# Two-layer GATv2 and GAT: the second node stage by four tiles and by pairs, and the first gathers of each edge stage earlier

## The chip, the core and the metric

One core of a Trainium2 chip runs the kernel. The time is device microseconds from start to end of one execution; of the kernel before, three executions were measured (median 3928.65 us, from 3922.63 to 3933.15). Engines: TensorE (PE, and PEld for its weight loads), VectorE (DVE), ScalarE (ACT), GpSimd (POOL) and SyncE (SP), which issues the plain DMAs. Each engine works off its own instructions in order and meets the others at semaphores.

## The reference

A graph of 6250 nodes with 256 features and 100,000 edges, sorted by destination. Two attention layers, then a third of another kind, with residual and layer norm:

```python
def gatv2(x, src, dst, Wl, Wr, att, b):           # 4 heads of 64
    xl, xr = x @ Wl, x @ Wr
    e = leaky_relu(xl[src] + xr[dst], 0.2)
    logits = sum(e * att, per head)
    alpha = softmax of logits over the edges of each dst
    return segment_sum(xl[src] * alpha, dst) + b

h = elu(gatv2(x, src + loops, dst + loops, Wl1, Wr1, att1, b1))
h = gatv2(h, src + loops, dst + loops, Wl2, Wr2, att2, b2)
x = layernorm(x + h)
# 8 heads of 32: Wh = x @ W; e = leaky_relu(Wh[src].a1 + Wh[dst].a2)
x = layernorm(x + gat8(x, src, dst, W, a))
```

## The kernel before

The nodes are 49 tiles of 128. The program alternates node stages and edge stages: node stage 0 (to 136 us), edge stage 0, node stage 1 (1272 to 1461), edge stage 1, node stage 2 (2596 to 2731), edge stage 2, and a last node stage from 3841 on. A node stage makes the table of `xl` rows that the next edge stage gathers from, and an array of rows z (`z_dram`) of own rows' sums. An edge stage takes the edges in chunks of 128, 16 chunks a group, 52 groups. GpSimd gathers the source rows of a chunk from the table by an indirect DMA (L743, `gathered<-table,idx`), TensorE and ScalarE make the logits, VectorE weights the rows (L1602, `gathered` times its factor) and TensorE sums them per destination (L1177) into `pS`, which VectorE adds to `acc_mem`.

The second node stage (l = 1) does for each tile t: SyncE loads the tile's own rows from the first table (L510); VectorE combines them with the tile's sums: own rows times a weight (L1420), sums times a weight (L1421), their sum (L1423); GpSimd adds the bias (L696); ScalarE takes the exponent (L801), VectorE makes the elu of it (L1453, L1455); TensorE turns the tile (L1032, into `pZ`), ScalarE copies it to SBUF (L829); TensorE makes the products with Wl and Wr (L1045 and L1049, eight weight loads) into two halves of `pS`. The result for Wr is kept as three parts in bf16, `x`: ScalarE copies part 0 (L859; L858 copies xr itself), TensorE subtracts it from PSUM (L1055), ScalarE copies part 1 (L863), TensorE subtracts it (L1060), ScalarE copies part 2 (L867). ScalarE copies the Wl result to `xls` (L845), GpSimd adds xr to it (L702), and SyncE stores both (L535 into the table, L539 into z).

The order of this work is written by `tiles(engine, (part, lag), ..., ring)`: in step s the engine issues each part for tile s minus its lag, in the order listed; a ring of two or four is the number of buffers that the steps go round. For l = 1 the calls are

```python
tiles(sp, (load, 0), (store, 5), (store_z, 6), ring=4)
tiles(pool, (biased, 0), (clear, 0), (self_sum, 4), ring=4)
tiles(act, (merge, 0), (part0, 3), (turned, 2), (products, 3), (part1, 3), (exponent, 0), (part2, 3))
tiles(pe, (rest1, 3), (products, 2), (rest2, 3), (turn_h, 1))
tiles(dve, (combine, 0), (elu, 1))
```

After a node stage GpSimd waits until everything is stored and `G`, whose memory the node stage shares with the gathered rows, is free; then it enters the loop of gathers, where the group's row numbers (`idx`) and target numbers (`DT`) come from SyncE's queue.

Of the kernel before, what the change touches and what calls it, by code (L numbers as in the profile page):

```python
# [17 lines left out]
P = 128  # L18
GI = 16
# [3 lines left out]
D = 256  # L23
# [31 lines left out]
def gnn_program(nc, x, src, dst, wl1, wr1, att1, b1, wl2, wr2, att2, b2, w_gat, a_gat, out):  # L55
# [19 lines left out]
    with ExitStack() as ctx:  # L75
# [72 lines left out]
        bias = sb("bias", [P, D])  # L148
        minus_b = in_g(P // 2).bitcast(BF16)
# [3 lines left out]
        g_at[0] -= 4 * D  # L153
        res8 = in_g(8, D)
        g_at[0] -= 4 * D
        own8 = in_g(8, ROW)
        g_at[0] -= 8 * ROW
        own = in_g(4, ROW)
        r1 = in_g(2, D)
        g_at[0] += 3 * D  # L160
        zs = res
        att_pos = attb[:, 1, :]
        tmp = in_g(4, D)
        hbuf = in_g(4, D)
        ex = in_g(2, D)
        nd = in_g(6, 4 * TILES)
        small = in_g(32, 8)
        small = small.rearrange("p (s b) k -> p s b k", s=4)
# [7 lines left out]
        pM = psum("pM", [P, 512])  # L176
        pX, pR = pS[:, 0:2], pS[:, 2:4]
        pSum = [pS[:, 2, 0:D], pS[:, 3, 0:D], pL[:, 0:D], pM[:, 0:D],
# [51 lines left out]
        own_in = [sem(f"own_in{b}") for b in range(2)]  # L230
# [19 lines left out]
        p1_ready = sem("p1_ready")  # L250
        sub1_done = sem("sub1_done")
# [177 lines left out]

        def heads_first(row):  # L430

            return row.rearrange("o (a h k) -> o h k a", a=Q, h=8)[:, 0:4]
# [27 lines left out]
        def _(sp):  # L460
# [38 lines left out]

            def node_loads(l):  # L500

                def load(t, b, h):
# [41 lines left out]

                if l == 2:
                    tiles(sp, (load, 0), (load_res, 4), (store, 12), (keep, 10), ring=8)
                elif l == 3:
                    tiles(sp, (load, 0), (store, 11), ring=8)
                elif l == 0:
                    tiles(sp, (load, 0), (store, 6), (store_z, 7), ring=4, apart=APART)  # L550
                else:
                    tiles(sp, (load, 0), (store, 5), (store_z, 6), ring=4)
# [4 lines left out]
            def group_loads(l):  # L557
                H = heads(l)

                def body(gh, b):  # L560
                    G1 = gh * 2 + (b + l * NG)
                    k0 = (gh * 2 + b) * GI
                    if not (static(G1) and G1 < 2):
                        sp.wait_ge(dt_free, 1)
                        take(sp, (dt_free, 1))
                    sp.dma_start(idx[:, b, :], idx_dram[bass.ds(gh * 2 + b, 1)].rearrange("o p i -> p (o i)")).then_inc(idx_in[b], 16)
                    sp.dma_start(DT[:, b, :], rel_dram[bass.ds(k0, GI), :].rearrange("k e -> (k e)").partition_broadcast(P)).then_inc(relb_in[b], 16)
# [56 lines left out]
            sp.wait_ge(pre_rel, 16)  # L624
            sp.wait_ge(pre_flag, 64)
            sp.wait_ge(pre_idx, 16)
# [14 lines left out]
        def _(pool):  # L641
# [21 lines left out]
            def node_pool(l):  # L663
# [30 lines left out]
                def biased(t, b, h):  # L694
                    pool.wait_ge(acc_read, t + 1)
                    nc.gpsimd.tensor_tensor(tmp[:, b % 2, :], tmp[:, b % 2, :], bias[:], ALU.add).then_inc(o_ready, 1)  # L696

                def self_sum(t, b, h):
                    pool.wait_ge(p0_ready, t + 1)
# [10 lines left out]
                elif l == 1:  # L710
                    tiles(pool, (biased, 0), (clear, 0), (self_sum, 4), ring=4)
                else:
                    tiles(pool, (clear, 0))

# [3 lines left out]
                if l < 2:  # L718
                    for b in range(4):
                        pool.wait_ge(z_stored[b], 16 * QUARTER[b] * (l + 1))  # L720
                if l == 1:
                    pool.wait_ge(sub2_done, TILES)
                if l > 0:
                    pool.wait_ge(h_ready, l * TILES)
                if l == 2:
                    for b in range(4):
                        pool.wait_ge(hx_stored[b], 16 * QUARTER[b])

                for b in range(2):
                    pool.wait_ge(stored[b], 16 * HALF[b] * (l + 1))  # L730

            def gathers(l):
# [24 lines left out]
        def _(act):  # L757
# [38 lines left out]
            def node_act(l):  # L796
                def exponent(t, b, h):
                    act.wait_ge(o_ready, t + 1)
                    if not (static(t) and t < 2):
                        act.wait_ge(h_ready, t - 1)  # L800
                    nc.scalar.activation(ex[:, b, :], tmp[:, b, :], ACT.Exp).then_inc(elu_exp, 1)  # L801
# [22 lines left out]
                def turned(t, b, h):  # L824
                    b, h = by_two(b, h) if l == 2 else (b, h)
# [5 lines left out]
                def products(t, b, h):  # L831
                    T = t + l * TILES
                    b, h = by_two(b, h) if l == 2 else (b, h)
# [20 lines left out]
                def part0(t, b, h):  # L854
# [3 lines left out]
                    nc.scalar.activation(xr[:, b, :], pR[:, b, 0:D], ACT.Copy)  # L858
                    nc.scalar.activation(part(t, 0), pR[:, b, 0:D], ACT.Copy).then_inc(p0_ready, 1)  # L859

                def part1(t, b, h):
                    act.wait_ge(sub1_done, t + 1)
                    nc.scalar.activation(part(t, 1), pR[:, b, 0:D], ACT.Copy).then_inc(p1_ready, 1)  # L863

                def part2(t, b, h):
                    act.wait_ge(sub2_done, t + 1)
                    nc.scalar.activation(part(t, 2), pR[:, b, 0:D], ACT.Copy).then_inc(xr_ready, 1)  # L867

                def merge(t, b, h):

                    late = EARLY - 1 if l == 1 else EARLY - 2
# [9 lines left out]
                elif l == 1:  # L881
                    tiles(act, (merge, 0), (part0, 3), (turned, 2), (products, 3), (part1, 3), (exponent, 0), (part2, 3))
# [5 lines left out]
            def edge_act(l):  # L888
# [11 lines left out]
                def body(gh, b, first, second, late):  # L900
                    c = 1 - b
                    for i in range(GI):
# [17 lines left out]
                        if second and i == 9:  # L920
                            act.wait_ge(fx_spread, up(fx_spread))
                            nc.scalar.activation(resc[:, 0:H], pM[:, 264:264 + H], ACT.Identity, scale=first_row[:, 0:1],
# [36 lines left out]
        def _(pe):  # L959
# [36 lines left out]
            def node_pe(l):  # L996
# [38 lines left out]
                def products(t, b, h):  # L1035
                    T = t + l * TILES
                    b = b % 2
# [3 lines left out]
                    if l < 2 and not (l == 0 and static(t) and t < 2):  # L1041
                        pe.wait_ge(xr_ready, T - 1)
                    width = 272 if l == 2 else D + 4
# [3 lines left out]
                    if l < 2:  # L1047
                        for q in range(2):
                            mm = nc.tensor.matmul(pR[:, b, 0:D], hT[:, b, q * P:(q + 1) * P], W[:, q, D + 4:2 * D + 4],  # L1049
# [3 lines left out]
                def rest1(t, b, h):  # L1053
                    pe.wait_ge(p0_ready, t + 1)
                    nc.tensor.matmul(pR[:, b, 0:D], minus_b, part(t, 0), start=False, stop=True,  # L1055
                                     skip_group_check=True).then_inc(sub1_done, 1)

                def rest2(t, b, h):
                    pe.wait_ge(p1_ready, t + 1)
                    nc.tensor.matmul(pR[:, b, 0:D], minus_b, part(t, 1), start=False, stop=True,  # L1060
# [4 lines left out]
                elif l == 1:  # L1065
                    tiles(pe, (rest1, 3), (products, 2), (rest2, 3), (turn_h, 1))
# [126 lines left out]
        def _(dve):  # L1193
# [133 lines left out]
            def node_dve(l):  # L1327
# [46 lines left out]
                def combine(t, b, h):  # L1374
                    merged(t, b, h)
                    if static(t) and t == EARLY - 1:
                        denominators(slice(EARLY, TILES), 1)

                def merged_two(t, b, h):
# [13 lines left out]
                    if not (static(t) and t < 4):  # L1393
# [336 lines left out]
```

## Time and profile before

| | before |
|---|---|
| median of 3 (us) | 3928.65 |
| range | 3922.63 to 3933.15 |
| profiled execution, its time | 3925.32 |
| its span | 3923.5 |
| TensorE busy | 3502.7 (89%) |
| VectorE busy | 3289.8 (84%) |
| ScalarE busy | 1275.1 (32%) |
| GpSimd busy | 2686.1 (68%) |

The shares are of the whole span. The three edge stages make up most of it, the second node stage 189 us, so what happens in that stage has to be read from stretches of the trace. In the trace's views an operation is named by its line, its engine and `out<-in`; `gathered` is the memory `G`, which the node stages also use for hT, tmp, ex, the own rows and others, so that many operations read `gathered<-gathered`.

### The profile page before, as it was taken

The page shows a single profiled execution, that of the slowest core. Times are in us where ns is not written, and L with a number is a line of the kernel's source. Part 1 is how long each engine was busy: PE and PEld are TensorE (multiplying, and loading weights), DVE is VectorE, ACT ScalarE, POOL GpSimd, SP SyncE. Part 2 cuts the span into 40 slices and gives each one's busy share as a digit, 9 for nine tenths or more (in the row PEclk, how much of TensorE's full clock was granted, in tenths as well). Part 3 has the DMA queues.
Part 4 walks back from the last instruction along what each step waited for, and adds up shares of the span by engine and source line. Part 5 has one row for each costly group of instructions (what it writes and reads, how often), then busy time and mean ns, then how long its engine had stood idle before and what let it go on. Part 6 is the DMA issues. An engine that isn't in the chain of part 4 may idle for free. (4 is left out here: it accounts for less than half of the span.)

```text
span 3923.5 us, 115394 instructions
## 1 busy us (share of the span) xinstructions
PE 3502.7 (89%) x30761; PEld 2578.2 (66%) x30762; DVE 3289.8 (84%) x9995; ACT 1275.1 (32%) x4307; POOL 2686.1 (68%) x2910
## 2 busy tenths in 40 slices
PE   8799999999998669999999999978687888878876
PEld 6677777777776547777777777756454555545544
DVE  6588888888888756889889888886688888888887
ACT  5433333333332553333333333324111111111113
POOL 4577777777774557777777777723777777777760
PEclk9999999999999999999999999989789999899989
DMA  6555454454553335545545545436555555555544
GB/s 172 168 142 143 137 145 141 138 144 140 138 143 81 102 112 146 144 139 142 142 137 143 142 139 143 136 107 191 137 145 142 140 144 143 141 141 145 144 121 131
DMA packets 321784, 546.79 MB, mean 139 GB/s; under 512 B 115678, under 2 KB 207496, under 8 KB 321688
## 3 DMA queue, kind: packets, MB, share of 16 engines
q0 software_dynamic: 120320, 338.39, 31.6%
q1 hardware_dynamic: 190432, 203.65, 17.3%
q10 hardware_dynamic: 10936, 3.62, 0.4%
q8 instruction: 41, 0.67, 0.1%
q14 instruction: 55, 0.45, 0.0%
HBM read 497.10 MB, written 48.31 MB: 139 GB/s over the span
## 5 line engine op out<-in xcount | busy, mean ns | idle before, releaser
L743 POOL DMA_INDIRECT gathered<-table,idx x2496 | 2476.2, 992 | 811.0 <-issue 560.6
L1177 PE MATMUL pS<-gathered,Dm 128*128 128x264 f32 x4992 | 1690.2, 422 | 104.6 <-DVE Dm L1580 54.9
L1565 DVE TENSOR_TENSOR acc_mem<-acc_mem,pS 128x264 f32 x2496 | 1044.8, 419 | 164.3 <-PE pS L1177 115.7
L1116 PE MATMUL pZ<-DT,x 128*128 128x128 bf16 x9984 | 1089.8, 221 | 17.2 <-DVE DT L1525 13.6
L1116 PEld LDWEIGHTS pZ<-DT,x 128*128 x9984 | 874.9, 99 | 326.5 <-issue 52.8
L926 ACT ACTIVATE reluT<-pZ 128x256 f32<-128x256 f32 x1664 | 638.7, 384 | 1129.2 <-PE pZ L1122 1037.9
L1177 PEld LDWEIGHTS pS<-gathered,Dm 128*128 128x128 f32 x4992 | 798.2, 201 | 236.2 <-DVE gathered L1602 105.8
L1122 PE MATMUL pZ<-ident,gathered 128*128 128x128 f32 x3328 | 935.2, 281 | 12.3 <-DMA gathered<-table,idx 12.0
L1602 DVE TENSOR_TENSOR gathered<-gathered 128x256 f32<-128x256 f32 x2496 | 938.0, 415 | 1.9 <-ACT gathered L918 1.0
L1580 DVE TENSOR_TENSOR Dm<-pS,rel_items 128x256 f32<-128x256 f32 x1239 | 514.2, 415 | 0.0
L1122 PEld LDWEIGHTS pZ<-ident,gathered 128*128 128x128 f32 x3328 | 471.3, 142 | 16.7 <-DMA gathered<-table,idx 15.1
L1108 PEld LDWEIGHTS pL<-DT,x 128*128 x2496 | 236.1, 105 | 217.4 <-issue 117.1
L1108 PE MATMUL pL<-DT,x 128*128 128x128 bf16 x2496 | 324.2, 236 | 37.5 <-ACT first_row L912 28.5
L1130 PE MATMUL pL<-reluT,attpad 128*32 128x128 f32 x6656 | 268.5, 279 | 0.1
L1130 PEld LDWEIGHTS pL<-reluT,attpad 128*32 128x32 f32 x6656 | 156.7, 109 | 51.0 <-ACT reluT L926 0.9
L1045 PE MATMUL pS<-W,gathered 128*128 128x260 f32 (+1 forms) x588 | 168.7, 410 | 18.3 <-ACT gathered L829 16.0
L1616 DVE TENSOR_TENSOR_SCAN F<-flags,cT 128x128 f32<-128x128 f32 x156 | 67.3, 431 | 127.3 <-ACT cT L911 125.5
L894 ACT ACTIVATE lin<-gathered 128x128 f32<-128x128 f32 x52 | 21.7, 418 | 446.6 <-DMA gathered<-table,idx 446.6
L1525 DVE TENSOR_SCALAR DT<-DT,iota_part 128x2048 bf16<-128x2048 bf16 x156 | 116.3, 745 | 25.7 <-DMA DT<-rel_dram 25.6
L1045 PEld LDWEIGHTS pS<-W,gathered 128*128 128x128 f32 x588 | 102.5, 193 | 53.0 <-ACT gathered L829 29.6
L1145 PE MATMUL pL<-ident,lin 128*128 128x128 f32 x156 | 53.0, 339 | 78.5 <-ACT lin L894 78.5
L696 POOL TENSOR_TENSOR gathered<-gathered,bias 128x256 f32<-128x256 f32 x49 | 35.8, 730 | 116.9 <-DVE gathered L1423 116.9
(238 smaller groups left out, 3157.6 us busy)
## 6 DMA issues: line engine op xcount, KB each, us to landing
DT<-rel_dram SPq DMA_DIRECT2D x156, 512.0 KB
gathered<-table,idx POOLq DMA_INDIRECT x2496
table<-xls SPq DMA_DIRECT2D x147, 132.0 KB, 1.9
flags<-flag_dram SPq DMA_DIRECT2D x416, 32.0 KB
flags<-flag_dram SPq DMA_DIRECT2D x52, 256.0 KB
gathered<-table SPq DMA_DIRECT2D x98, 132.0 KB, 2.1
gathered<-in_x SPq DMA_DIRECT2D x98, 128.0 KB, 2.2
z_dram<-gathered SPq DMA_DIRECT2D x98, 128.0 KB, 1.8
```

Of the source, the lines that this page charges most:

```text
L743: nc.gpsimd.indirect_dma_start(out=G[:, b, i, :], out_offset=None, in_=tab[l], in_offset=bass.IndirectOffsetOnAxis(ap=idx[:, b, i:i + 1], ...
L926: nc.scalar.activation(relu_slot(i), z_slot(i), ACT.Relu).then_inc(relu_done, 1)
L1045: mm = nc.tensor.matmul(pX[:, b, 0:width], hT[:, b, q * P:(q + 1) * P], W[:, q, 0:width], start=(q == 0), stop=(q == 1))
L1108: mm = nc.tensor.matmul(pL[:, 0:P], s3[:, bass.ds(tk[i], 1), s, GI - 1 - i:9 * GI - 1 - i].rearrange("p o c -> p (o c)"), moving, start=(i ...
L1116: mm = nc.tensor.matmul(z_slot(i)[:, half], x3[:, bass.ds(tk[i], 1), s, half].rearrange("p o c -> p (o c)"), moving, start=(s == 0), stop= ...
L1122: mm = nc.tensor.matmul(z_slot(i)[:, half], G[:, b, i, half], ident[:], is_transpose=True, start=False, stop=True)
L1130: nc.tensor.matmul(pL[a * (P // Q):(a + 1) * (P // Q), 0:P], attpad[:, q, ATT0 - k:ATT0 - k + P // Q], relu_slot(Q * k + a)[:, q * P:(q + ...
L1177: nc.tensor.matmul(pS[:, i % 4, 0:ROW], Dm[:, i % 8, :], G[:, at[0], at[1], :], start=True, stop=True).then_inc(seg_done, 1)
L1525: v.tensor_scalar(DT[:, b, :], DT[:, b, :], iota_part[:, 0:1], None, ALU.is_equal).then_inc(dt_ready, 1)
L1565: link(v.tensor_tensor(acc_at(n), acc_at(n), pS[:, n % 4, 0:ROW], ALU.add))
L1580: ins = v.tensor_tensor(Dm[:, 2 * p % 8:2 * p % 8 + 2, :], numbers.unsqueeze(1).to_broadcast([P, 2, P]), rel.unsqueeze(2).to_broadcast([P, ...
L1602: ins = v.tensor_tensor(gv, gv, row[:, D:D + H].unsqueeze(2).to_broadcast([P, H, D // H]), ALU.mult)
```

## The change

It has three parts. First, the second node stage is put in another order. TensorE's result for Wr goes to four PSUM banks in turn (`later_pR`) in place of two halves, its four parts stand at lags 0 to 3, and ScalarE's at lags 0 to 6. VectorE's combination (`merged_two`, now also for l = 1) and elu, the bias on GpSimd and the exponent take two tiles in one instruction. The loaded rows have four buffers in place of two. SyncE's parts and lags stay, but for two that act at the last tile alone.

```diff
-                    tiles(act, (merge, 0), (part0, 3), (turned, 2), (products, 3), (part1, 3), (exponent, 0), (part2, 3))
+                    tiles(act, (merge, 0), (exponent, 0), (turned, 2), (part0, 4), (products, 4), (part1, 5), (part2, 6), ring=4)
...
-                    tiles(pe, (rest1, 3), (products, 2), (rest2, 3), (turn_h, 1))
+                    tiles(pe, (turn_h, 0), (products, 1), (rest1, 2), (rest2, 3), ring=4)
...
-                    tiles(dve, (combine, 0), (elu, 1))
+                    tiles(dve, (merged_two, 0), (elu, 2), ring=4)
...
-                    tiles(pool, (biased, 0), (clear, 0), (self_sum, 4), ring=4)
+                    tiles(pool, (biased, 0), (clear, 0), (self_sum, 5), ring=4)
...
-                    tiles(sp, (load, 0), (store, 5), (store_z, 6), ring=4)
+                    tiles(sp, (load, 0), (ahead, 0), (store, 5), (targets, 5), (store_z, 6), ring=4)
...
-                        if not (static(t) and t < 2):
-                            sp.wait_ge(acc_read, t - 1)
-                        sp.dma_start(own[:, b % 2, :], tab[0][rows(t), :]).then_inc(own_in[b % 2], 16)
+                        if not (static(t) and t < 4):
+                            sp.wait_ge(acc_read, t - 3)
+                        sp.dma_start(own[:, b, :], tab[0][rows(t), :]).then_inc(own_in[b], 16)
```

Second, at each switch to an edge stage the row numbers and the first target numbers are asked for at the last tile, and the first group of gathers stands ahead of the loop and waits for the table stores alone; the other waits come ahead of the second group.

```diff
+                def ahead(t, b, h):
+                    if static(t) and t == TILES - 1:
...
+                        for k in range(2):
+                            row_numbers(l, 0, k)
...
+                body(0, 0)
+                second_half_free(l)
+                body(0, 1)
                 pool.addr_align(256, max_nops=0)
-                with pool.Fori(0, NG // 2) as j:
+                with pool.Fori(1, NG // 2) as j:
```

Third, in the last edge stage the factors of the weighting and of the rescaling are read from PSUM; ScalarE writes the factors there by an exponent of its own, beside the one into `G`.

```diff
-                                nc.scalar.activation(G[:, c, :, D:ROW], per_h(pM[:, P:2 * P], H), ACT.Exp).then_inc(ex_ready, 1)
+                                nc.scalar.activation(G[:, c, :, D:ROW], per_h(pM[:, P:2 * P], H), ACT.Exp)
+                                nc.scalar.activation(factors[:], per_h(pM[:, P:2 * P], H), ACT.Exp).then_inc(ex_ready, 1)
...
-                                ins = v.tensor_tensor(gv, gv, row[:, D:D + H].unsqueeze(2).to_broadcast([P, H, D // H]), ALU.mult)
+                                of_row = factors[:, at[1] + k, :] if l == 2 else row[:, D:D + H]
+                                ins = v.tensor_tensor(gv, gv, of_row.unsqueeze(2).to_broadcast([P, H, D // H]), ALU.mult)
```

ScalarE in the second node stage before, one tile in the steady part (`x<-pS` parts 2, 0 and 1, `gathered<-pS` xr, `gathered<-pZ` the turned tile, the last row but one the exponent):

```order
L867 ACTIVATE x<-pS 128x256 [waits sub2_done]
L858 ACTIVATE gathered<-pS 128x256 [waits mm_done]
L859 ACTIVATE x<-pS 128x256
L829 ACTIVATE gathered<-pZ 128x256 [waits mm_done,h_turned]
L845 ACTIVATE xls<-pS 128x260 [waits stored1,mm_done]
L863 ACTIVATE x<-pS 128x256 [waits sub1_done]
L801 ACTIVATE gathered<-gathered 128x256 [waits h_ready,o_ready]
```

ScalarE after, one step of the same part, with the exponent of its pair (L839 the exponent, L867 the turned tile, L896 and L897 part 0 and xr, L883 xls, L901 and L905 parts 1 and 2):

```order
L839 ACTIVATE gathered<-gathered 128x512 [waits h_ready,o_ready]
L867 ACTIVATE gathered<-pZ 128x256 [waits mm_done,h_turned]
L896 ACTIVATE x<-pS 128x256 [waits self_z,mm_done]
L897 ACTIVATE gathered<-pS 128x256
L883 ACTIVATE xls<-pS 128x260 [waits self_z,stored0,mm_done]
L901 ACTIVATE x<-pM 128x256 [waits sub1_done]
L905 ACTIVATE x<-pL 128x256 [waits sub2_done]
```

Before, one exponent and three parts of one and the same tile stand in each step; after, there is one exponent for two tiles, the parts of one step belong to three tiles, and the copy to xls has moved from lag 3 to lag 4, behind the exponent of a later pair.

VectorE in the same stage before, a tile's combination, an elu, and the first operation of the next tile:

```order
L1420 TENSOR_TENSOR gathered<-gathered 128x256 [waits own_in1]
L1421 TENSOR_TENSOR gathered<-acc_mem,gathered 128x256
L1423 TENSOR_TENSOR gathered<-gathered 128x256 [waits node_step]
L1453 TENSOR_SCALAR gathered<-gathered 128x256 [waits elu_exp]
L1455 SCALAR_TENSOR_TENSOR gathered<-gathered 128x256 [waits elu_step]
L1420 TENSOR_TENSOR gathered<-gathered 128x256 [waits own_in0,h_ready]
```

VectorE after, a pair's combination, the elu of the pair before it:

```order
L1441 TENSOR_TENSOR gathered<-gathered 128x2x256 [waits h_in1,h_in0,h_ready]
L1442 TENSOR_TENSOR gathered<-acc_mem,gathered 128x512
L1444 TENSOR_TENSOR gathered<-gathered 128x512 [waits node_step]
L1479 TENSOR_SCALAR gathered<-gathered 128x512 [waits elu_exp]
L1481 SCALAR_TENSOR_TENSOR gathered<-gathered 128x512 [waits elu_step]
```

Each operation now takes a pair, a combination waits for two loads, and the elu is that of the pair before, not of the tile before.

SyncE's rows in the steady part of this stage are those of before: load, table store, z store, step by step.

## Rows read from the trace of the kernel before

**Rows 1.** Stretches: bounds, length, busy PE, PEld, DVE, ACT, POOL, clock, DMA, GB/s.

```profile
1272.00:1282.00 10.00, 4.51 (x12) 3.27 (x12) 9.04 (x21) 1.63 (x4) 5.38 (x12) 0.50 0.18 46
1302.00:1452.00 150.00, 104.98 (x495) 77.10 (x493) 98.05 (x204) 91.26 (x288) 83.24 (x165) 1.00 0.35 108
2900.00:3700.00 800.00, 644.08 (x3428) 407.50 (x3429) 706.52 (x2196) 101.45 (x425) 611.68 (x618) 0.91 0.52 142
```

**Rows 2.** Groups of 1302 to 1452: busy, mean ns, then idle before and releaser.

```profile
L867 ACT ACTIVATE x<-pS 128x256 f32 (+1 forms) x42 | 16.1, 384 | 59.1 <-PE pS L1060 59.1
...
L1055 PE MATMUL pS<-x,gathered 128*128 (+1 forms) x41 | 11.5, 281 | 43.3 <-ACT x L859 43.3
```

**Rows 3.** Timeline of node stage 1: start, us, engine, line, operation, shape, [idle before].

```profile
1427.56 0.39 ACT L829 ACTIVATE gathered<-pZ 128x256 f32<-128x256 f32 x1
...
1427.82 0.41 ACT L845 ACTIVATE xls<-pS 128x260 f32<-128x260 f32 x1
...
1428.13 0.73 POOL L696 TENSOR_TENSOR gathered<-gathered,bias 128x256 f32<-128x256 f32 x1 [1.73 <-DVE gathered L1423]
...
1428.19 1.11 PE L1045 MATMUL pS<-W,gathered 128*128 128x260 f32 x4
...
1429.53 0.83 DVE L1455 SCALAR_TENSOR_TENSOR gathered<-gathered 128x256 f32<-128x256 f32 x1
1429.56 0.35 SPq L510 DMA_DIRECT2D gathered<-table  x1
...
1430.01 0.27 PE L1060 MATMUL pS<-x,gathered 128*128 x1
...
1430.12 0.38 PE L1032 MATMUL pZ<-ident,gathered 128*128 128x128 f32 x2
...
1430.62 0.43 DVE L1420 TENSOR_TENSOR gathered<-gathered 128x256 f32<-128x256 f32 x1 [0.26 <-DVE gathered L1455]
...
1431.22 0.40 ACT L829 ACTIVATE gathered<-pZ 128x256 f32<-128x256 f32 x1
...
1432.71 0.29 DVE L1453 TENSOR_SCALAR gathered<-gathered 128x256 f32<-128x256 f32 x1 [0.87 <-ACT gathered L801]
...
1433.03 0.51 DVE L1455 SCALAR_TENSOR_TENSOR gathered<-gathered 128x256 f32<-128x256 f32 x1
...
1433.69 0.71 DVE L1420 TENSOR_TENSOR gathered<-gathered 128x256 f32<-128x256 f32 x1 [0.15 <-DVE gathered L1455]
```

**Rows 4.** Timeline of node stage 2: VectorE on a pair (first of three operations).

```profile
2643.22 0.69 DVE L1402 TENSOR_TENSOR gathered<-gathered 128x512 f32<-128x512 f32 x1
```

**Rows 5.** Timeline of the start of node stage 1: products on TensorE.

```profile
1278.15 2.10 PE L1045 MATMUL pS<-W,gathered 128*128 128x260 f32 x4 [0.47 <-ACT gathered L829]
```

**Rows 6.** Page, part 6: DMA issues, KB each, median us from issue to landing.

```profile
table<-xls SPq DMA_DIRECT2D x147, 132.0 KB, 1.9
...
gathered<-table SPq DMA_DIRECT2D x98, 132.0 KB, 2.1
```

**Rows 7.** Timelines at the second and third switch: table stores, first gather.

```profile
1460.05 0.33 SPq L535 DMA_DIRECT2D table<-xls  x1
...
1464.26 0.98 POOL L743 DMA_INDIRECT gathered<-table,idx  x1 [3.38 <-POOLq L374]
...
2727.20 2.34 SPq L535 DMA_DIRECT2D table<-xls  x2
...
2736.26 1.33 POOL L743 DMA_INDIRECT gathered<-table,idx  x1 [18.90 <-POOLq L374]
```

**Rows 8.** Gathers in the last edge stage: group of 2900 to 3700, and timeline.

```profile
L743 POOL DMA_INDIRECT gathered<-table,idx x618 | 612.4, 991 | 188.6 <-issue 175.2 <-POOLq L374 13.4
...
3302.37 0.75 DVE L1602 TENSOR_TENSOR gathered<-gathered 128x256 f32<-128x256 f32 x2
...
3302.53 1.08 POOL L743 DMA_INDIRECT gathered<-table,idx  x1 [0.30 <-issue]
...
3303.91 0.95 POOL L743 DMA_INDIRECT gathered<-table,idx  x1 [0.30 <-issue]
```

More of the change, by code:

```diff
@@ L229, in gnn_program @@
         h_in = [sem(f"h_in{b}") for b in range(4)]
-        own_in = [sem(f"own_in{b}") for b in range(2)]
+        own_in = h_in
         z_stored = [sem(f"z_stored{b}") for b in range(4)]
@@ L498, in rows, with row_numbers, target_numbers @@
                 return bass.ds(t * P, P)
+            def row_numbers(l, gh, b):
+                if not (static(gh) and l == 0 and gh == 0):
+                    sp.wait_ge(dt_free, 1)
+                    take(sp, (dt_free, 1))
+                sp.dma_start(idx[:, b, :], idx_dram[bass.ds(gh * 2 + b, 1)].rearrange("o p i -> p (o i)")).then_inc(idx_in[b], 16)
+            def target_numbers(gh, b):
+                k0 = (gh * 2 + b) * GI
+                sp.dma_start(DT[:, b, :], rel_dram[bass.ds(k0, GI), :].rearrange("k e -> (k e)").partition_broadcast(P)).then_inc(relb_in[b], 16)
             def node_loads(l):
@@ L543, in keep, with targets @@
                     sp.dma_start(hx_dram[rows(t), :], hbuf[:, b % 4, :]).then_inc(hx_stored[b % 4], 16)
+                def ahead(t, b, h):
+                    if static(t) and t == TILES - 1:
+                        if l == 0:
+                            sp.wait_ge(pre_idx, 16)
+                        for k in range(2):
+                            row_numbers(l, 0, k)
+                def targets(t, b, h):
+                    if static(t) and t == TILES - 1:
+                        if l == 0:
+                            sp.wait_ge(pre_rel, 16)
+                        target_numbers(0, 0)
                 if l == 2:
-                    tiles(sp, (load, 0), (load_res, 4), (store, 12), (keep, 10), ring=8)
+                    tiles(sp, (load, 0), (ahead, 0), (load_res, 4), (store, 12), (targets, 12), (keep, 10), ring=8)
                 elif l == 3:
@@ L549, in node_loads @@
                 elif l == 0:
-                    tiles(sp, (load, 0), (store, 6), (store_z, 7), ring=4, apart=APART)
+                    tiles(sp, (load, 0), (ahead, 0), (store, 6), (targets, 6), (store_z, 7), ring=4, apart=APART)
                 else:
-                    tiles(sp, (load, 0), (store, 5), (store_z, 6), ring=4)
+                    tiles(sp, (load, 0), (ahead, 0), (store, 5), (targets, 5), (store_z, 6), ring=4)
                 if l == 3:
@@ L562, in body @@
                     k0 = (gh * 2 + b) * GI
[L563 to L567, printed above, removed]
+                    if not (static(gh) and gh == 0):
+                        row_numbers(l, gh, b)
+                    if not (static(gh) and gh == 0 and b == 0):
+                        target_numbers(gh, b)
                     if not (static(G1) and G1 < 2):
@@ L797, in exponent @@
                 def exponent(t, b, h):
[L798 to L801, printed above, removed]
+                    if b % 2:
+                        return
+                    n = pair(t)
+                    act.wait_ge(o_ready, t + n)
+                    if not (static(t) and t < 4):
+                        act.wait_ge(h_ready, t - 4 + n)
+                    nc.scalar.activation(ex[:, b:b + n, :], tmp[:, b:b + n, :], ACT.Exp).then_inc(elu_exp, n)
                 def normal(t, b, h):
@@ L1040, in products @@
                         pe.wait_ge(xls_ready, T - 1)
[L1041 removed]
+                    if l == 0 and not (static(t) and t < 2):
                         pe.wait_ge(xr_ready, T - 1)
+                    if l == 1 and not (static(t) and t < 4):
+                        pe.wait_ge(xr_ready, T - 3)
                     width = 272 if l == 2 else D + 4
@@ L1392, in merged_two @@
                     num = acc[:, bass.ds(t, n), 0:D]
-                    if not (static(t) and t < 4):
+                    if l > 1 and not (static(t) and t < 4):
                         dve.wait_ge(sum_ready, t + ((l - 2) * TILES - 4 + n))
+                    if l == 1 and not (static(t) and t < 4):
+                        dve.wait_ge(h_ready, t - 4 + n)
                     if l == 3:
```

131 lines of the change are left out of this document (60 added, 71 removed).

## Prediction

> **What bounds the kernel now.** I read the summary of stretches first, then the groups of instructions of the second node stage, then its timeline tile by tile, then the order of each engine before and after. The summary of stretches [rows 1] says that nothing in the second node stage (1272 to 1461 us) is saturated: in its steady part of 150 us TensorE works 105, VectorE 98, ScalarE 91 and GpSimd 83. The groups [rows 2] say what all that idle time is: TensorE stands 43.3 us for ScalarE's first copy (L859) ahead of L1055, and ScalarE stands 59.1 us for L1060 ahead of L867. The two hand one tile back and forth and neither has another tile to go on with. The timeline [rows 3] gives the period: L829 starts at 1427.56 and again at 1431.22, so 3.66 us a tile. SyncE's queue has slack there: a row of the first table is asked for at 1429.56 (L510), lands about 2.1 us later [rows 6], and VectorE uses it at 1433.69 (L1420): 2.0 us to spare.
>
> In the third edge stage another engine is the bound: GpSimd works 612 of 800 us, all 618 gathers, and 175.2 of its 188.6 idle us are issue [rows 1, 8].
>
> **The change, part by part. First, the node stage.** The edit does remove the hand-over: with four banks L1055 and L1060 take tiles whose copies were made a step before, and the 3.66 us would fall. But VectorE, the exponent and GpSimd's bias now go by pairs, and the copy to xls comes four steps after the exponent, while SyncE's order stays as it was: load of tile s, table store of s-5, store of z of s-6. I follow one pair, M meaning VectorE's three combining operations on tiles k and k+1, k even. M needs the load of k+1. That load stands in SyncE's queue behind the table store of tile k-5 (step k), which waits for ScalarE's copy of k-5 (L883 of after). On ScalarE that copy is issued in step k-1, behind the exponent of the pair k-2 (step k-2), which needs the bias on GpSimd, which needs M of the pair k-2. So M(k) cannot begin before M(k-2), its bias, its exponent, ScalarE's two steps behind that, a store, a load and its landing are all over. A fourth buffer for the loaded rows doesn't help, since the load isn't kept back by a buffer but by the queue. Before, the same loop ran over four tiles rather than two, with the 2.0 us to spare.
>
> The cycle, with zero at the end of M(k-2):
> - Bias on a pair. VectorE's operations take 0.43 us on one tile and 0.69 on two [rows 3, 4], so 1.6 times; L696 takes 0.73, so 1.2 (bounds 0.73 and 1.46), with hand-over 1.3. The exponent is one more operation of ScalarE, whose L829 takes 0.40 on a tile [rows 3], so 0.65 on two: 2.0.
> - Beside it VectorE does the elu of the pair k-4. On one tile its two operations take 0.29 and 0.51, the second in another tile 0.83 [rows 3]. On two tiles by the same 1.6, that is 1.3 to 1.8, and 2.1 if the first is stretched as the second is, which I take, as GpSimd's bias lies beside both.
> - TensorE turns tile k-4 (0.38): 2.5. Then the products of k-5 last 1.82 (L1045 1428.19 to L1060 1430.01), the two subtractions 0.11 each as L1060 to L1032 shows, and the turning of k-3 0.38: 4.9.
> - ScalarE copies what was turned, makes part 0 and the copy of xr, then xls: starts 0.27 apart, the last one 0.41 long [rows 3]: 6.15. What ScalarE has between the two turnings (about 1.9) is hidden under the products.
> - From the end of that copy to the issue of the load behind two stores: 1428.23 to 1429.56, 1.33: 7.5. Landing 2.1 [rows 6]: 9.6. M of a pair, three operations of 0.69 as the third stage has them [rows 4]: 2.1. So 11.7.
>
> That is at the full clock. TensorE would work about 4.8 of these 11.7 us. In the steady stretch it worked 0.70 of the time at a granted clock of 1.00; in the 10 us at the stage's start it worked 4.5 at a clock of 0.50 [rows 1], the lower of the two levels (1.2 and 2.4 GHz), and there the four instructions of L1045 took 2.10 us [rows 5] rather than 1.11 [rows 3], 1.9 times as long. At that level throughout, products (1.82) and two turnings (0.76) add 2.3: 14.0. The least is 10.6: elu at its shorter length (0.8) and a landing as short as the table store's 1.9. I take 12.8, half way from full to half clock, as the rows on either side lie equally near. Of the 49 tiles, 42 go by this cycle (the first few and the tail have no store ahead, or no load behind, and I put them equal): 21 x 12.8 = 269 against 42 x 3.66 = 154, **+115**. Bounds: +69 (10.6) and +140 (14.0).
>
> **Second, the switches.** The row numbers and first targets now come early and the first gathers wait for the table stores alone. At the second and third switch the last table store is issued at 1460.05 and about 2729.2 (the second of two, 2.34 us from 2727.20), the first gather at 1464.26 and 2736.26 [rows 7]. With 1.9 for the landing [rows 6] what can go is 2.3 and 5.2; the first switch I put at the larger of these, so 13 in all. The least is 3, if the gathers of the second half then stand for what the first no longer stands for. I take -9, as the rows put the end of the idle time down to GpSimd's own sequencer (L374), whose part may only come later.
>
> **Third, the third edge stage.** L1602 and the rescaling read their factor from PSUM; for that ScalarE writes a second exponent, 52 times. VectorE's work is not shorter for it. What can change is the gather beside it: 0.95 alone (3303.91), 1.08 beside L1602 (3302.53), 0.991 in the mean [rows 8]. If all came down to 0.95, 0.041 x 832 gathers = 34 us would go, as GpSimd is the bound there; most of the excess may come from other operations of VectorE with two inputs in SBUF, which stay. On the other side, an operation of ScalarE (0.27 us between starts, [rows 3]) stands ahead of the signal to VectorE: 52 x 0.27 = 14 if it lies on the path, and GpSimd's slots would come free later. ScalarE works 101 of 800 us [rows 1], so it is mostly hidden. I take **-15** (bounds -34 and +14).
> The Trainium skill, "SBUF — State Buffer", section "Who interferes with whom", says that an operation of VectorE with both inputs in SBUF takes only the read side of the port pair shared with GpSimd, and that building a gather's descriptors needs the write side (the page calls that inferred). By it this edit gives 0 and the time would be 15 us higher. The rows of 1.08 beside 0.95 speak against it, though one pair of rows is not much.
>
> The sum is 115 - 9 - 15 = +91. The profiled execution took 3925.3 (span 3923.5), which is 3 below the median of 3928.65; on the median it gives **4020**.
>
> **Rivals.**
> - *The cycle runs at the full clock*: 21 x 11.7 - 154 = +92, with the other two +68: 3997. For it: the clock was 1.00 with TensorE standing 43 us in this stage. Against it: it would idle more than half of each cycle. 0.20.
> - *The cycle runs at the low clock throughout*, 14.0: +140, with the other two +116: 4045. 0.10.
> - *The gathers don't shorten* (the page's rule): the forecast's cycle, 4035. 0.10.
> - *Faster*: SyncE's queue doesn't bind, because loads run ahead of the copies. Then TensorE's own work sets the pace, 105 / 41 = 2.56 a tile, say 2.8 with hand-overs: 45 x 0.86 = -39, and -63 with the rest: 3866. It decides as soon as a pair takes under 7.3 us. For it: the loads had 2.0 us of slack before. Against: the order of the three queues leaves no step in which a load could pass the store. 0.06.
> - *No change*: the cycle at its least and all that the switches and the gathers can give: 69 - 13 - 34 = +22, and an elu half as long would make it nothing: about 3930. 0.04.
>
> **How the numbers follow.** The forecast itself, 12.8 a pair, has 0.50; its own range is 4000 to 4040. The range, 3970 to 4058, leaves out the faster case and no change (0.10) and a tail of the full clock with all gains; at the top it takes in the low clock throughout with a little to spare for gathers that don't shorten. A measurement of this kernel tells 0.3% (12 us) from no change. Faster by more: 0.06; within: 0.04; slower: 0.90.
>
> **What would show it.** In the profile of the changed kernel: the first operation of a pair on VectorE standing for the load of the first table; SyncE's load issued right behind a table store; a pair every 11 to 14 us; a second node stage of about 300 us instead of 189, with the granted clock between 0.5 and 1.0. First gathers 2 to 4 us after the last table store. In the last edge stage a mean gather under 0.98. I am wrong if a pair takes less than 7.3 us, if VectorE waits for GpSimd or TensorE rather than for the load, or if the edge stages move by more than the node stage.

## The result and the profile after

The changed kernel takes 4041.3 us (median of 4, 4038.8 to 4042.7) against 3930.4 for the kernel before (median of 4; the three of the prediction gave 3928.65): a ratio of 1.0285, 95% interval 1.0267 to 1.0303. The forecast was 4020, 91 us slower; it is 111 us slower.

The page of the profile after, span 4037.0 (busy time by engine; then groups: busy, mean ns, idle time before them and what ended it; last a line of DMA issues):

```profile
PE 3531.1 (87%) x30761; PEld 2599.2 (64%) x30762; DVE 3269.1 (81%) x9875; ACT 1277.1 (32%) x4335; POOL 2672.8 (66%) x2886
...
L775 POOL DMA_INDIRECT gathered<-table,idx x2496 | 2461.2, 986 | 802.1 <-issue 553.4
...
L1441 DVE TENSOR_TENSOR gathered<-gathered 128x512 f32<-128x512 f32 (+1 forms) x50 | 34.0, 681 | 212.3 <-DMA gathered<-table 210.0
...
L726 POOL TENSOR_TENSOR gathered<-gathered,bias 128x512 f32<-128x512 f32 (+1 forms) x25 | 32.5, 1299 | 238.6 <-DVE gathered L1444 238.6
...
gathered<-table SPq DMA_DIRECT2D x98, 132.0 KB, 2.1
```

VectorE's first operation of a pair, L1441, has stood 212.3 us in all its 50 executions, which are those of the second and the third node stage, and all but 2.3 of that for the load `gathered<-table`; 206.3 us of it lie in the second node stage between 1290 and 1580. GpSimd's bias stood 238.6 us for VectorE. These loads still land in 2.1 us (median) as in [rows 6]: they are late because they are asked for late.

The timeline of one pair in the second node stage after (start, us, engine, line, operation):

```profile
1403.85 0.69 DVE L1441 TENSOR_TENSOR gathered<-gathered 128x512 f32<-128x512 f32 x1 [9.56 <-DMA gathered<-table]
...
1405.25 0.69 DVE L1444 TENSOR_TENSOR gathered<-gathered 128x512 f32<-128x512 f32 x1
1405.86 0.42 DVE L1479 TENSOR_SCALAR gathered<-gathered 128x512 f32<-128x512 f32 x1
1406.08 1.31 POOL L726 TENSOR_TENSOR gathered<-gathered,bias 128x512 f32<-128x512 f32 x1 [8.82 <-DVE gathered L1444]
1406.38 1.56 DVE L1481 SCALAR_TENSOR_TENSOR gathered<-gathered 128x512 f32<-128x512 f32 x1
...
1407.48 0.63 ACT L839 ACTIVATE gathered<-gathered 128x512 f32<-128x512 f32 x1 [6.66 <-issue]
...
1408.08 0.69 PE L1071 MATMUL pZ<-ident,gathered 128*128 128x128 f32 x2 [7.12 <-DVE gathered L1481]
...
1408.55 1.94 PE L1087 MATMUL pS<-W,gathered 128*128 128x260 f32 x4
...
1410.29 1.90 PE L1091 MATMUL pM<-W,gathered 128*128 128x256 f32 x4
...
1412.24 0.38 PE L1071 MATMUL pZ<-ident,gathered 128*128 128x128 f32 x2
...
1412.46 1.04 PE L1087 MATMUL pS<-W,gathered 128*128 128x260 f32 x4
...
1413.34 1.03 PE L1091 MATMUL pS<-W,gathered 128*128 128x256 f32 x4
1413.55 0.41 ACT L883 ACTIVATE xls<-pS 128x260 f32<-128x260 f32 x1
...
1414.15 0.33 SPq L550 DMA_DIRECT2D table<-xls  x1
...
1415.35 0.35 SPq L525 DMA_DIRECT2D gathered<-table  x1
1417.56 0.69 DVE L1441 TENSOR_TENSOR gathered<-gathered 128x512 f32<-128x512 f32 x1 [9.62 <-DMA gathered<-table]
```

The pair begins at 1403.85 and the next at 1417.56: 13.71 us, against 2 x 3.66 in [rows 3]. Read it from the middle. The xls copy of 1413.55 (L883) is followed by its store at 1414.15 (L550), this, with a store of z in between, by the load at 1415.35 (L525), and this, 2.2 us on, by L1441, which stood 9.62 us for it. Ahead of the copy stands all that the pair before set off: combination, bias, exponent, elu, turning, products, the second turning.

Stretches of the same stage (bounds, length, busy PE, PEld, DVE, ACT, POOL, clock, DMA share, GB/s):

```profile
1290.00:1580.00 290.00, 142.14 (x507) 107.00 (x505) 84.06 (x111) 87.92 (x274) 88.59 (x149) 0.75 0.19 59
1300.00:1380.00 80.00, 40.04 (x137) 30.15 (x135) 22.82 (x30) 22.60 (x71) 22.14 (x37) 0.76 0.19 60
```

TensorE, the busiest engine, works about half of the time, and the granted clock is 0.75 where it was 1.00 in [rows 1].

The stretches of the whole execution, from the first and last starts of the gathers and the last table store of each stage (us; a table worked out from the two traces; at the third switch the last store is the second of the two that its row counts):

```
                                   before    after   change
start to last table store           134.5    134.0     -0.5
switch to the first edge stage        8.5      2.8     -5.7
first edge stage, gathers          1089.5   1090.1     +0.6
last gather to last table store     227.4    363.2   +135.8
switch to the second                  4.2      2.7     -1.5
second edge stage, gathers         1088.0   1089.2     +1.2
third node stage, the same way      177.0    178.6     +1.6
switch to the third                   7.0      2.7     -4.3
third edge stage, gathers          1077.6   1063.4    -14.2
```

### The profile page after: what moved, and what is told of

Its sections match the earlier page's. It is cut to its first block and busy times, and to the rows that moved or that the text cites. A ratio compares the mean times of both kernels' runs of the same rounds, so it can differ in the third digit from the quotient of the medians.

```text
span 4037.0 us, 114993 instructions
## 1 busy us (share of the span) xinstructions
PE 3531.1 (87%) x30761; PEld 2599.2 (64%) x30762; DVE 3269.1 (81%) x9875; ACT 1277.1 (32%) x4335; POOL 2672.8 (66%) x2886
## 5 line engine op out<-in xcount | busy, mean ns | idle before, releaser
L1164 PE MATMUL pZ<-ident,gathered 128*128 128x128 f32 x3328 | 935.3, 281 | 8.9 <-DMA gathered<-table,idx 8.9
L1629 DVE TENSOR_TENSOR gathered<-gathered 128x256 f32<-128x256 f32 x1664 | 624.1, 415 | 1.1 <-ACT gathered L957 1.0
L1164 PEld LDWEIGHTS pZ<-ident,gathered 128*128 128x128 f32 x3328 | 471.2, 142 | 13.5 <-DMA gathered<-table,idx 11.8
L1629 DVE TENSOR_TENSOR gathered<-gathered,pZ 128x256 f32<-128x256 f32 x832 | 309.2, 412 | 1.6 <-ACT pZ L955 1.5
L1071 PE MATMUL pZ<-ident,gathered 128*128 128x128 f32 x294 | 65.0, 309 | 180.1 <-DVE gathered L1481 169.7
L1441 DVE TENSOR_TENSOR gathered<-gathered 128x512 f32<-128x512 f32 (+1 forms) x50 | 34.0, 681 | 212.3 <-DMA gathered<-table 210.0
L1087 PE MATMUL pS<-W,gathered 128*128 128x260 f32 (+1 forms) x588 | 185.6, 444 | 16.9 <-ACT gathered L867 16.3
L726 POOL TENSOR_TENSOR gathered<-gathered,bias 128x512 f32<-128x512 f32 (+1 forms) x25 | 32.5, 1299 | 238.6 <-DVE gathered L1444 238.6
L1071 PEld LDWEIGHTS pZ<-ident,gathered 128*128 128x128 f32 x294 | 42.2, 157 | 197.9 <-issue 98.6
```

The costliest lines, as they stand in the source:

```text
L1071: mm = nc.tensor.transpose(pZ[:, two, q * P:(q + 1) * P], hbuf[:, b, q * P:(q + 1) * P], ident[:])
L1087: mm = nc.tensor.matmul(pX[:, b, 0:width], hT[:, b, q * P:(q + 1) * P], W[:, q, 0:width], start=(q == 0), stop=(q == 1))
L1164: mm = nc.tensor.matmul(z_slot(i)[:, half], G[:, b, i, half], ident[:], is_transpose=True, start=False, stop=True)
L1629: ins = v.tensor_tensor(gv, gv, of_row.unsqueeze(2).to_broadcast([P, H, D // H]), ALU.mult)
```

## Experiments

My theory is that of the prediction: SyncE's queue closes a loop over one pair. Its rival is that the pairwise chain through VectorE, GpSimd, ScalarE and TensorE is slow by itself, and the load only happens to end the wait. Eight kernels tell these apart and take the other terms one by one; each is the changed kernel with one edit, but for the last, which has two.

**Stores two steps later.**

```diff
-tiles(sp, (load, 0), (ahead, 0), (store, 5), (targets, 5), (store_z, 6), ring=4)
+tiles(sp, (load, 0), (ahead, 0), (store, 7), (targets, 7), (store_z, 8), ring=4)
```

> The changed kernel with one edit: in the second node stage the table store and the z store stand two steps later in SyncE's queue (lags 7 and 8 in place of 5 and 6), so a load stands behind the store of a tile two earlier. Theory (SyncE's queue closes a loop over one pair: load behind store behind ScalarE's copy behind the exponent of the pair before): the loop now runs over two pairs. One pass took 13.7 us in the changed kernel (L1441 at 1403.85 and 1417.56), 11.9 at the full clock; per four tiles that is 3.0 to 3.4 us a tile in place of 6.85, so 42 x 3.5 to 3.9 = 145 to 160 us less: 3880 to 3895, under the kernel before. VectorE's 9.6 us stand for the load shrinks below 3. Rival (the chain through VectorE, GpSimd, ScalarE and TensorE for a pair is itself the cycle, and the load only lands last by chance): a pair still takes 12 to 14 us with another wait named, 4030 to 4041.

Measured: 3883.2 us, 0.988 of the kernel before (0.986 to 0.990). Nothing on the other four engines has another order.

**Stores four steps later** (lags 9 and 10).

> As the run before it, with lags 9 and 10: a load stands behind the store of a tile four earlier than in the changed kernel, so the loop through SyncE runs over three pairs. Theory: with 11.9 to 13.7 us over six tiles (2.0 to 2.3 a tile) SyncE no longer binds; what is left is TensorE's work of 2.56 a tile with hand-overs, 2.7 to 3.2 a tile: 42 x (6.85 - 2.95) = 164 less, 3865 to 3890. If the four buffers of loaded rows bind (a load waits for the combination four tiles before), the same as with lags 7 and 8. Rival as there: 4030 to 4041.

Measured: 3867.8 us, 0.983 of the kernel before (0.982 to 0.985), and a little under lags 7 and 8, so the four buffers don't bind. From the last gather to the last store the stage takes 189.2 us, against 363.2 in the changed kernel and 227.4 before it.

**Stores one step later** (lags 6 and 7).

> The changed kernel with the stores of the second node stage one step later (lags 6 and 7). Theory: the load of the pair's second tile then stands behind the store of k-6 rather than k-5, which ScalarE copies one step earlier, right behind the first turning of the pair (L883 at 1409.69 instead of 1413.55 in the changed kernel): the loop is still over one pair, 3.9 us shorter, 9.8 in place of 13.7 (9.3 to 10.5), 21 x 3.9 = 82 us less than 4041, so 3959 (3945 to 3970), between the changed kernel and that with lags 7 and 8. Rival (what lags 7 and 8 gave came from freeing the stores or the buffers in general, not from this loop's length): near 3883 already, or no change.

Measured: 3953.7 us. The four kernels with lags 5, 6, 7 and 9 in the same 80 us of the stage, one fence for each; the first row is the stretch (columns as above; it stands above for lag 5), the second what VectorE waited for there: us in total, times, longest.

Lag 5, the changed kernel:

```profile
DVE gathered L1441 <- DMA gathered<-table: 59.0, 6, 10.1
```

Lag 6:

```profile
1300.00:1380.00 80.00, 49.63 (x204) 37.87 (x203) 32.81 (x43) 35.11 (x110) 33.19 (x56) 0.87 0.27 84
...
DVE gathered L1441 <- DMA gathered<-table: 50.0, 9, 6.1
```

Lag 7:

```profile
1300.00:1380.00 80.00, 61.02 (x300) 45.54 (x300) 54.81 (x62) 52.14 (x164) 56.38 (x90) 1.00 0.41 128
...
DVE gathered L1441 <- DMA gathered<-table: 20.9, 11, 4.0
```

Lag 9, where no row of VectorE waiting for a load is left:

```profile
1300.00:1380.00 80.00, 73.40 (x343) 52.20 (x344) 73.28 (x73) 58.25 (x188) 80.00 (x102) 1.00 0.46 143
```

The wait for a load goes from 59.0 us in six pairs to 50.0 in nine, 20.9 in eleven and none, so 9.8, 5.6 and 1.9 us a wait. From one start of L1441 to the next the pair takes 13.7 us, then 9.7, 6.2 and 5.55. SyncE's two lags alone do all of this, and the first step, 4.0 us, is the distance between the two xls copies of a pair on ScalarE that the expectation gave, 3.9. That is the loop, and the rival falls: the work of a pair can go by in 5.55 us. With lag 9 the busy column points to the next bound. GpSimd works 80.00 of 80 us, and its operations are longer than they were. GpSimd and VectorE there (start, us):

```profile
1325.02 1.71 POOL L726 TENSOR_TENSOR gathered<-gathered,bias 128x512 f32<-128x512 f32 x1
...
1325.53 1.75 DVE L1442 TENSOR_TENSOR gathered<-acc_mem,gathered 128x512 f32 x1
...
1330.57 1.71 POOL L726 TENSOR_TENSOR gathered<-gathered,bias 128x512 f32<-128x512 f32 x1
...
1331.08 1.75 DVE L1442 TENSOR_TENSOR gathered<-acc_mem,gathered 128x512 f32 x1
```

The bias of a pair takes 1.71 us and L1442 beside it 1.75, where the changed kernel had 1.31 for the bias (1406.08) and 0.68 for L1442 (1404.46): busy time here is in part standing for the other engine, as far as these rows tell.

**TensorE kept busy**, 28 and then 60 times:

```diff
+                    if l == 1 and two == 0 and not (static(t) and t < 4):
+                        pe.wait_ge(ht_ready, T - 1)
+                        for _ in range(28):
+                            nc.tensor.transpose(pZ[:, two, 0:P], ident[:], ident[:])
```

> The changed kernel, with 28 turnings of the identity put on TensorE ahead of the turning of each even tile of the second node stage; they write where that turning writes after them and nothing reads them. About 5.3 us at the full clock, into an idle stretch of 7.05 us. Theory (the first tile's products of a pair take 3.4 us rather than 1.8 because TensorE's clock is granted low after that idle stretch): the clock in the stage stays at 1.00, a pair takes about 11.9 instead of 13.7, 21 x 1.8 = 38 us less: about 4003. Rival (the products are slow for another reason, the memory they share with the elu or the bias): a pair stays at 13.7 or longer, 4041 or more.

Measured: 4037.5 us in one run. The 28 turnings took 3.1 us, not 5.3, and left TensorE 3.7 us idle; the granted clock was 0.88 in the 80 us. The products behind them (timeline):

```profile
1406.60 1.52 PE L1091 MATMUL pS<-W,gathered 128*128 128x260 f32 x4
...
1407.92 1.91 PE L1095 MATMUL pM<-W,gathered 128*128 128x256 f32 x4
```

The changed kernel had 1.94 and 1.90 here. One half is somewhat shorter, the other is not, and this single run settled nothing.

> The changed kernel with 60 turnings of the identity ahead of the turning of each even tile of the second node stage, where 28 of them took 3.1 us and left 3.7 us of TensorE idle. At the 0.11 us that one took they last 6.6 us of 7.05. Theory (an idle TensorE is what makes the first products of the pair slow): granted clock at least 0.95 in the steady part, the eight products of the first tile 1.9 to 2.1 us instead of 3.4, a pair 12.0 to 12.4 instead of 13.7: 4005 to 4012. Rival (products are slow for another cause): 3.4 us again, 4038 to 4050.

Measured: 4015.2 us in two runs (4012.1 and 4018.3). The timeline:

```profile
1341.07 0.69 DVE L1445 TENSOR_TENSOR gathered<-gathered 128x512 f32<-128x512 f32 x1 [7.78 <-DMA gathered<-table]
...
1345.52 1.14 PE L1091 MATMUL pS<-W,gathered 128*128 128x260 f32 x4
...
1346.50 1.03 PE L1095 MATMUL pM<-W,gathered 128*128 128x256 f32 x4
...
1353.08 0.69 DVE L1445 TENSOR_TENSOR gathered<-gathered 128x512 f32<-128x512 f32 x1 [7.89 <-DMA gathered<-table]
```

Its stretch:

```profile
1300.00:1380.00 80.00, 76.86 (x571) 68.95 (x571) 26.28 (x35) 26.77 (x84) 25.93 (x44) 1.00 0.23 71
```

The products take 1.14 and 1.03, as the second tile of a pair had them in the changed kernel, a pair takes 12.0 us, and the granted clock is 1.00 over the 80 us in place of 0.76. The pair is as expected, but the time is 3 to 10 us above it. From the first pair to the last the starts of VectorE's pairs are 36 us closer together (the last at 1541.49, in the changed kernel at 1577.36), and 10 of these are lost again in the tail: the last table store comes only 26 us earlier (1564.14 against 1590.23), since two sets of 60 turnings, 6.7 us each, stand there ahead of the last tiles with no idle stretch to hide them. So 1.7 us of each pair are the lower clock and come from the idle stretch, which the loop makes; 12.0 is the loop by itself.

**The factors in SBUF again**, without the second exponent.

```diff
-                                of_row = factors[:, at[1] + k, :] if l == 2 else row[:, D:D + H]
+                                of_row = row[:, D:D + H]
```

> The changed kernel with the third part undone: in the last edge stage the factors are read from SBUF as before, without the second exponent. Theory (VectorE's two inputs in SBUF lengthen the gathers beside it, and GpSimd is the bound there): the last edge stage, from first to last gather, goes back from 1063.4 us to 1077.6, the mean gather from below 0.98 to 0.99: 4055. Rival (an operation of VectorE with two inputs in SBUF does not hold a gather back; the 14 us come from the earlier start): stage and time as in the changed kernel, 4041.

Measured: 4055.3 us, 14 more than the changed kernel; the last edge stage takes 1077.8 us.

**The second exponent alone.**

> The changed kernel, with the second exponent of the last edge stage kept, written to PSUM and read by nothing: VectorE's weighting and rescaling read SBUF as in the kernel before. Theory (the second exponent is hidden, since ScalarE works about an eighth of that stage): the last edge stage as without it, 1077 to 1079 us from first to last gather, 4055 to 4057. Rival (0.27 us ahead of VectorE's signal is on the path of each group): 1077.8 + 14 = 1092, 4069; then the reads from PSUM would give 28 rather than 14.

Measured: 4055.8 us, the stage 1078.5. The group of gathers from 2900 to 3900, and of the second exponent where there is one (busy, mean ns, idle before), in the changed kernel:

```profile
L775 POOL DMA_INDIRECT gathered<-table,idx x782 | 760.2, 972 | 240.3 <-issue 213.8 <-POOLq L374 26.5
...
L955 ACT ACTIVATE pZ<-pM 128x128 f32<-128x128 f32 x49 | 13.3, 272 | 0.0
```

With the factors in SBUF:

```profile
L775 POOL DMA_INDIRECT gathered<-table,idx x773 | 765.4, 990 | 235.5 <-issue 217.9 <-POOLq L374 17.7
```

With both exponents and the factors read from SBUF:

```profile
L775 POOL DMA_INDIRECT gathered<-table,idx x773 | 765.5, 990 | 236.0 <-issue 210.1 <-POOLq L374 25.6 <-PE pL L1150 0.3
...
L955 ACT ACTIVATE pZ<-pM 128x128 f32<-128x128 f32 x48 | 13.1, 273 | 0.0
```

The mean gather is 972, 990 and 990 ns, and 991 in [rows 8]. An exponent of 272 ns 52 times would be 14 us on the path; the stages differ by 0.7 (1078.5 against 1077.8), no more than one and the same edge stage does from run to run (the first: 1088.6 to 1090.6). The reads from PSUM alone are worth 15 us of stage, and 0.018 us over 832 gathers is as much. The counterpart of the slow row in [rows 8] shows it singly. In the changed kernel a gather beside the weighting is as short as the short one there:

```profile
3306.99 0.75 DVE L1629 TENSOR_TENSOR gathered<-gathered,pZ 128x256 f32<-128x256 f32 x2
...
3307.10 0.94 POOL L775 DMA_INDIRECT gathered<-table,idx  x1 [0.30 <-issue]
```

**The zeroing by pairs**, with lags 9 and 10: `clear` takes two tiles in one copy behind one L688.

> The kernel with store lags 9 and 10, and in the second node stage GpSimd's zeroing of the sums goes by pairs too: one L688 and one copy for two tiles. There GpSimd worked all of 80 us, at 5.55 us a pair. Theory (GpSimd is the bound once SyncE's loop is gone): one L688 of 0.2 to 0.4 and some 0.2 of the copy fall away in each pair, until TensorE (73.4 of 80, 5.1 a pair) is the bound: 24 x 0.4 to 0.5 = 10 to 11 us less than 3868, 3857. Rival (GpSimd is busy only because it stands in the port it shares with VectorE, and the time would go into the other operations): 3864 to 3868.

Measured: 3861.1 us, 0.983 of the kernel before (0.981 to 0.984), the lowest median of all, though this interval and that of lags 9 and 10 overlap. In the trace the pair takes 5.31 us instead of 5.55, and GpSimd still works 80.00 of 80 us. Half of what was expected of a pair came. The zeroing in the timeline of this kernel, and behind it the sums of own rows (`self_sum`) of two tiles:

```profile
1327.20 1.09 POOL L700 COPY acc_mem<-zeros 128x528 f32 x1
...
1328.26 2.03 POOL L744 TENSOR_TENSOR gathered<-xls,gathered 128x256 f32<-128x256 f32 x2
```

and of the one before it, with lags 9 and 10 alone:

```profile
1327.28 0.40 POOL L701 COPY acc_mem<-zeros 128x264 f32 x1
...
1327.64 1.17 POOL L733 TENSOR_TENSOR gathered<-xls,gathered 128x256 f32<-128x256 f32 x1
...
1329.08 0.40 POOL L701 COPY acc_mem<-zeros 128x264 f32 x1
```

By the starts of GpSimd's operations, a pair had two L688 (0.58 and 0.31 us), two copies (0.36 each), two sums (1.13 each) and the bias (1.68): 5.55. Now it has one L688 (0.58), the copy of two tiles (1.06), two sums that take 1.99 together, and the bias (1.68): 5.31. So the zeroing itself gained nothing: the L688 of 0.31 that went came back in the copy. The whole gain of 0.24 is in the sums, which the edit does not touch. That is not the way that was expected; the time, 3861, lies between the 3857 of the theory and the 3864 to 3868 of the rival, and whether the port or the work itself holds GpSimd stays open.

## Why the prediction was right, and where it missed

**The loop** was right, mechanism and place: the wait that I had named is the longest that VectorE has in the stage, and the runs with other lags show it.

**The size of the cycle** was the term that was off: 12.8 forecast, 13.7 measured ((1567.71 - 1292.85) / 20 between the starts of L1441). With 42 tiles that is +134 against +115, and 135.8 was measured in the stretch; the 42 tiles and the equal head and tail held. The 4041 lies in the range (3970 to 4058), and 1 us above the forecast's own 4000 to 4040. Step by step, us after the end of the combination at 1405.94:

```
                               forecast (full clock)   measured
exponent ended                        2.0                2.2
elu ended                             2.1                2.0
first turning ended                   2.5                2.8
second turning ended                  4.9                6.7
copy to xls ended                     6.15               8.0
load issued                           7.5                9.4
next combination began                9.6               11.6
next combination ended               11.7               13.7
```

The first turning itself is 0.3 late (0.69 long instead of 0.38); nearly all of the rest comes between the first and the second turning, where the products stand: 1.94 and 1.90 us, not 1.82 for both. The step that failed is the half-way choice between the clocks. I had averaged the two levels over the cycle, but the loop runs only through the first tile of the pair, which comes right after the idle stretch (7.1 us before L1071) and has the low clock whole; the second tile's products have the full clock (1.04 and 1.03) and lie beside the loop. In figures: the choice allowed 1.1 us a pair for the clock, and 1.7 were measured with TensorE kept busy; the other 0.3 is the loop at the full clock, 12.0 where the sum had 11.7. The rival of 14.0, to which I gave 0.10, was nearest. A slip beside it: the least cycle, 0.8 and 0.2 under 11.7, is 10.7 and not 10.6, which changes the lower bound by 2 us.

**The switches** gave 11.5 us and not 9 (5.7, 1.5 and 4.3). Table store and first gather after:

```profile
134.14 0.33 SPq L550 DMA_DIRECT2D table<-xls  x1
...
136.95 0.97 POOL L775 DMA_INDIRECT gathered<-table,idx  x1 [1.25 <-POOLq L374]
...
1590.23 0.33 SPq L550 DMA_DIRECT2D table<-xls  x1
...
1592.96 0.98 POOL L775 DMA_INDIRECT gathered<-table,idx  x1 [1.90 <-POOLq L374]
...
2858.78 2.34 SPq L550 DMA_DIRECT2D table<-xls  x2
...
2863.51 0.98 POOL L775 DMA_INDIRECT gathered<-table,idx  x1 [14.67 <-POOLq L374]
```

The first switch before, which the prediction put at 5.2 by the likeness of the third:

```profile
134.64 0.33 SPq L535 DMA_DIRECT2D table<-xls  x1
...
143.13 0.97 POOL L743 DMA_INDIRECT gathered<-table,idx  x1 [6.93 <-POOLq L374]
```

After, a gather begins 2.7 to 2.8 us behind the issue of the last store, at all three (at the third of the second of two, about 2860.8), so it waits for the landing (1.9 in [rows 6]) and 0.9 more. The doubt that GpSimd's own sequencer would keep a part fell: [rows 7] had named L374 as the end of that idle time, and the rows after still do, but with the early requests for row numbers and without the other waits most of it went. The edit makes both changes together, and no run tells them apart. The second group, which now carries these waits, held nothing up: the first two edge stages are within 1.2 us.

**The third edge stage** gave 14.2 against 15, with the cause that was named: shorter gathers. The rival by the Trainium skill, "SBUF — State Buffer", section "Who interferes with whom", fell. By its inference, that an operation with two SBUF inputs does not stand in the way of building descriptors, the gathers would have kept their length; here 832 operations with one of their inputs moved to PSUM (and with them the rescaling, once a group) took the mean gather from 990 to 972 ns, so the measurement decides against it for this kernel, and the second exponent alone changed nothing. Which part of the gather was held is not shown: it also reads its row numbers, `idx`. Of the 41 ns above 0.95 in [rows 8] less than half went; in the changed kernel a gather beside another operation of VectorE (L1666 at 3305.69) still takes 1.06. Not every operation of VectorE has this effect: the gather of 0.95 that the prediction calls alone (3303.91) had a scan of VectorE, L1622 at 3304.01, beside it.

**The faster rival** gave 3866 for a kernel that was not there, one in which SyncE's queue does not bind. With the stores four steps later 3867.8 was measured, and a pair took 5.55 where the rival had 5.6. That it came so near is in part luck. It has TensorE's own work set the pace, but there TensorE worked 73.40 of 80 us and GpSimd 80.00, and with GpSimd's operations changed the pair went to 5.31: the pace was not TensorE's. Its sum also takes 45 tiles where the cycle takes 42, with which it would be 3868 or 3869.

## What to carry to other kernels

When a stage is put into another order, write down for each in-order queue what stands ahead of what, the DMA queue too, and look for loops: a load behind a store of a tile that the loaded tile's predecessor must finish first is a serial chain, however many buffers there are. Count over how many tiles the loop runs; here two lags of SyncE's, four steps longer, were worth 174 us (4041 to 3868). And where a loop makes TensorE idle, price what comes first behind the idle stretch at the low clock, whole, not at a mean.

## What the runs showed of the hardware

TensorE's clock followed its idle stretches closely: behind 7.1 us of idling the first tile's products took 1.94 and 1.90 us, behind 3.7 us 1.52 and 1.91, where it had been kept busy 1.14 and 1.03, and in the changed kernel the second tile's were back at 1.04 and 1.03 within the same cycle. Operations of VectorE and GpSimd that lay beside one another were longer, one of them 2.6 times. From the changed kernel, where few lie side by side, to lags 9 and 10, where VectorE works 73 and GpSimd 80 of 80 us, L1442 went from 0.68 to 1.75 us, L1479, which reads one tensor, from 0.42 to 0.95, GpSimd's sum of own rows from 0.72 to 1.16 and its bias from 1.31 to 1.71. L1481 went the other way, from 1.56 to 0.83: in the changed kernel the bias lies beside it, with lags 9 and 10 it does not. So a forecast that adds up lengths of operations that stood alone comes out short there. Which operand of which engine holds the other up, no run shows.
